# State-space stage: y gathered turned and one step later, part of the C product on GpSimd, normalisation on ScalarE, residual on TensorE

## The edit

In the state-space stage alone: (1) `collect` takes h as the stationary operand and the identity as the moving one, in 16 transposes of 128 columns instead of four matmuls of 512, and stands one step later; `y_ps` and `zs` so hold tokens on the partitions, `project_z` computes z in that layout, and the gated result is turned back by 16 transposes (`gated`) that ScalarE copies out (`take_g`). (2) For the eight state indices in SHARED, GpSimd multiplies the last quarter of h by C, for which the C rows go to DRAM and are read back to all partitions; VectorE multiplies the other three quarters. (3) ScalarE normalises x in place of GpSimd, with a bias that VectorE makes (`mean_part`). (4) TensorE adds the residual by matmuls with the identity ahead of the output projection, and ScalarE copies the sum out (`take_o`), where VectorE added. `fill` is used 22 times per chunk instead of 18, and the work of `side` and `between` is laid out anew.

```diff
+    SHARED = (0, 1, 2, 3, 4, 5, 12, 14)
...
+            def load_c(i, b, n):                      # SyncE
+                c, k = 2 * i + b, SHARED.index(n)
+                wait_apart(sp, s_prst, 32 * (c + 1), s_w)
+                wait_apart(sp, s_hp, NP * c + k - RC + 1, s_w)
+                sp.dma_start(cc[:, k % RC, :], c_dram[b, n:n + 1, :].partition_broadcast(P)
+                             ).then_inc(s_c[k % RC], 16)
...
-            def norm_apply(c):                        # GpSimd
-                    last = nc.gpsimd.tensor_scalar(xn[:, t, :], xn[:, t, :], mv[:, t, 0:1], rs[:, t:t + 1],
-                                                   ALU.subtract, ALU.mult)
...
+            def times_c(c, n):                        # GpSimd, behind bx of step n + 4
+                k = SHARED.index(n)
+                wait(pool, s_c[k % RC], 16 * ((NP // RC) * c + k // RC + 1))
+                wait(pool, s_sv, NS * c + n + 1)
+                nc.gpsimd.tensor_tensor(h[:, n % HR, KI - 1, :], h[:, n % HR, KI - 1, :], cc[:, k % RC, :], ALU.mult
+                                        ).then_inc(s_hp, 1)
...
+            def normalize(c, t):                      # ScalarE
+                wait(act, s_mr, c + 1)
+                last = nc.scalar.activation(xn[:, t, :], xn[:, t, :], ACT.Identity, bias=mr[:, t:t + 1],
+                                            scale=rs[:, t:t + 1])
+            def take_o(c, half):
+                wait(act, s_full, fill_O(c, half) + 1)
+                nc.scalar.copy(flat(xres[:, 2 * half:2 * half + 2, :]), fill[:, :]).then_inc(s_free, 1)
+            def take_g(c, b, d):
+                wait(act, s_full, fill_G(c, d) + 1)
+                nc.scalar.copy(turned(b, d), fill[:, :].rearrange("p (t q) -> p t q", t=TT)).then_inc(s_free, 1)
...
+                if n in (5, 6) and has_prev:          # ScalarE, side
+                    take_g(c - 1, 1 - b, 2 * n - 10)
+                if n in (7, 8) and two:
+                    normalize(c + 2, 2 * n - 14)
+                    normalize(c + 2, 2 * n - 13)
+                    if n == 14:
+                        take_conv(c + 2, b, 0)
...
+            def turn_back(bank, b, d):                # TensorE
+                for t in range(TT):
+                    last = nc.tensor.transpose(bank[:, t * P:(t + 1) * P], zs[:, b, t, d * P:(d + 1) * P], ident[:, :])
+                return last
...
                 for t in (2 * half, 2 * half + 1):    # project_out
+                    nc.tensor.matmul(fill[:, (t % 2) * DM:(t % 2 + 1) * DM], ident[:, :], xres[:, t, :],
+                                     start=True, stop=False)
...
-            def collect(n):
+            def collect(c, n):
                 for d in range(KI):
-                    last = nc.tensor.matmul(y_ps[:, d, :], ident[:, :], h[:, n % HR, d, :],
-                                            start=False, stop=(n == NS - 1))
+                    if n in SHARED and d == KI - 1:
+                        wait(pe, s_hp, NP * c + SHARED.index(n) + 1)
+                    for t in range(TT):
+                        last = nc.tensor.matmul(y_ps[:, t, d * P:(d + 1) * P], h[:, n % HR, d, t * P:(t + 1) * P],
+                                                ident[:, :], is_transpose=True, start=False,
+                                                stop=(n == NS - 1 and d == KI - 1))
...
-                    if n in (12, 13, 14):
-                        convolve(c + 2, n - 12)
+                    if n == 14:
+                        convolve(c + 2, 0)
+                        convolve(c + 2, 1)
+                    if n == 15:
+                        convolve(c + 2, 2)
...
-            def residual(c, half):                    # VectorE, twice per chunk
-                nc.vector.tensor_tensor(flat(xres[:, 2 * half:2 * half + 2, :]), fill[:, :],
-                                        flat(xres[:, 2 * half:2 * half + 2, :]), ALU.add).then_inc(s_free, 1)
+            def mean_part(c):
+                wait(dve, s_rs, c + 1)
+                nc.vector.scalar_tensor_tensor(mr[:, :], mv[:, :, 0], -1.0, rs[:, :], ALU.mult, ALU.mult
+                                               ).then_inc(s_mr, 1)
...
+                mine = KI - 1 if n in SHARED else KI  # VectorE, times_c
+                nc.vector.tensor_tensor(h[:, n % HR, 0:mine], h[:, n % HR, 0:mine],
+                                        c_ps[:, None, :].to_broadcast([P, mine, CH]), ALU.mult
                                         ).then_inc(s_hc, 1)
```

More of the change, by code:

```diff
@@ L63, in ssm_stage @@
     RB = 4
+    RC = 2
+    SHARED = (0, 1, 2, 3, 4, 5, 12, 14)
+    NP = len(SHARED)
+    assert NP % RC == 0 and BR == RB
     NR = NS + 1
@@ L99, in ssm_stage @@
         rs = sb("rs", [P, TT])
+        mr = sb("mr", [P, TT])
         xT = sb("xT", [P, KM, CH])
@@ L109, in ssm_stage @@
         p1 = sb("p1", [NR, CH], BF16)
-        zs = sb("zs", [P, 2, KI, CH])
+        zs = sb("zs", [P, 2, TT, DI])
         dt = sb("dt", [P, 2, KI, CH])
@@ L120, in ssm_stage @@
         xres = sb("xres", [P, TT, DM])
-        y_ps = ps("y_ps", [P, KI, CH])
+        cc = sb("cc", [P, RC, CH])
+        y_ps = ps("y_ps", [P, TT, DI])
         dA = ps("dA", [P, 2, CH])
@@ L137, in ssm_stage @@
         s_rs = sem("s_rs")
+        s_mr = sem("s_mr")
         s_xn = sem("s_xn")
@@ L168, in ssm_stage @@
         s_hc = sem("s_hc")
+        s_hp = sem("s_hp")
+        s_c = [sem(f"s_c{k}") for k in range(RC)]
         s_ys = sem("s_ys")
@@ L174, in ssm_stage @@
         FIRST = 25
-        EACH = 18
+        EACH = 22
         def known(c, value):
@@ L183, in base @@
             if known(c, NC - 1):
-                return base(NC - 2) + 9
-            return EACH * c + FIRST - 2
+                return base(NC - 2) + 13
+            return EACH * c + FIRST + 16 - EACH
         def after_out(c):
-            return 3 if known(c, 0) else 5
+            return 3 if known(c, 0) else 9
         def fill_T(c, k):
@@ L219, in fill_dt, with fill_G @@
             return fill_rows(c) + 1
-        def fill_O(c, half):
[L222 to L226, removed]
+        def fill_G(c, d):
+            if known(c, NC - 1):
+                return base(NC - 1) + 6 + d
+            if known(c, NC - 2):
+                return base(NC - 1) + d
+            return base(c + 1) + 3 + d
+        def fill_O(c, half):
+            return fill_G(c, KI) + half
         def fill_Z(c, d):
@@ L231, in fill_Z @@
             return base(c - 1) + after_out(c - 1) + d
+        end_banks = (fill[:, :], c_ps[:, :], dA[:, 0, :], dA[:, 1, :])
         def tokens(c, i, b):
@@ L315, in chunk @@
                         load_b(*nxt(i, b), n + 3 - NS)
+                    if n - RC in SHARED:
+                        load_c(i, b, n - RC)
+                    elif n - RC + NS in SHARED and has_prev:
+                        load_c(*prv(i, b), n - RC + NS)
                     if n == 2 and has_prev:
@@ L319, in chunk @@
                         store_rows(*nxt(i, b))
-                    if n == 13 and has_prev:
+                    if n == 15 and has_prev:
                         store_x1(*prv(i, b))
             every_chunk(sp, prologue, chunk)
+            for n in range(NS - RC, NS):
+                if n in SHARED:
+                    load_c(NI - 1, 1, n)
             load_res(NI - 1, 1)
@@ L393, in chunk @@
                         bb[:, n % RB, None, :].to_broadcast([P, KI, CH]), ALU.mult).then_inc(s_bx, 1)
+                    if n - BR in SHARED:
+                        times_c(c, n - BR)
+                    elif n - BR + NS in SHARED and has_prev:
+                        times_c(c - 1, n - BR + NS)
                     if n == 6 and has_next:
                         rest(c + 1, 1 - b)
-                    if n == 8 and has_two(i):
-                        norm_apply(c + 2)
                     if n == 9 and has_next:
@@ L409, in _ @@
             every_chunk(pool, prologue, chunk)
+            for n in range(NS - BR, NS):
+                if n in SHARED:
+                    times_c(NC - 1, n)
         @block.scalar
@@ L446, in take_z, with turned @@
                 nc.scalar.copy(zs[:, b, d, :], fill[:, :]).then_inc(s_free, 1)
+            def turned(b, d):
+                return zs[:, b, :, d * P:(d + 1) * P]
+            def take_g(c, b, d):
+                wait(act, s_full, fill_G(c, d) + 1)
+                nc.scalar.copy(turned(b, d), fill[:, :].rearrange("p (t q) -> p t q", t=TT)).then_inc(s_free, 1)
             def silu_xc(c, b):
@@ L506, in prologue @@
                 nc.scalar.activation(aneg[:, :, :], alog[:, :, :], ACT.Exp).then_inc(s_aexp, 1)
+                for t in range(TT):
+                    normalize(0, t)
                 take_xT(0, 0)
@@ L524, in prologue @@
                 second_part(0, 0)
+                for t in range(TT):
+                    normalize(1, t)
                 for d in range(KI):
@@ L532, in prologue, with between @@
```

(146 more changed lines are left out.)

22 lines of the change are left out of this document (7 added, 15 removed).

## The computation

```python
# x is [2, 2048, 256]; D_INNER = 512, 16 state indices n
def ssm(x, ...):                     # called on layernorm(x)
    x_ssm, z = split(x @ W_in.T)
    xc = silu(causal_dwconv(x_ssm, conv_w, conv_b))       # 4 taps
    dt_raw, B, C = split(xc @ W_x.T, [1, 16, 16])
    dt = softplus(dt_raw * dt_w + dt_b);  A = -exp(A_log)
    h[l] = exp(dt[l] * A) * h[l-1] + dt[l] * B[l] * xc[l]  # for each n
    y[l] = sum_n h[l, :, n] * C[l, n] + xc[l] * D_param
    return (y * silu(z)) @ W_out.T
x1 = x + ssm(layernorm(x))
# then attention (16 heads) and a top-2 mixture of 8 experts, both with rmsnorm and a residual
```

## The kernel as it stood

| what | value |
|---|---|
| time, median of 3 runs | 3472.24 us (3469.24 to 3472.93) |
| the profiled execution: its own time, its span | 3464.76 us, 3464.1 us |
| mean granted TensorE clock | 0.927 of full speed |
| busy over the whole span: PE, DVE, ACT, POOL | 85%, 71%, 54%, 30% |

### One profiled run, no edit

The page is one execution under the profiler, slowest core; times in us unless marked ns, Lnnn a source line. Parts: engine busy times, 40 slices in busy tenths (PEclk is TensorE's granted clock), DMA queues, the critical chain, the costliest instruction groups (busy, mean ns, idle before and its releaser), DMA issues. The chain is left out here.

```text
span 3464.1 us, 45140 instructions
## 1 busy us (share of the span) xinstructions
PE 2931.5 (85%) x12880; PEld 1119.1 (32%) x12881; DVE 2463.2 (71%) x2802; ACT 1877.2 (54%) x3418; POOL 1049.5 (30%) x556
## 2 busy tenths in 40 slices
PE   5799899888776869999999999999999872999990
PEld 1234344433333412222222222222222252566650
DVE  0699999999995588888887888888888364111113
ACT  3656665666542427776776767676677710222220
POOL 2888878877861610000000000000000035100006
PEclk8999999999988969999999999999999975999995
DMA  1111111111112521111111111111111036111114
GB/s 41 43 49 55 38 49 55 49 40 49 49 37 74 184 64 38 34 30 31 29 38 38 38 38 29 38 37 38 29 27 29 14 113 230 48 45 45 45 36 144
DMA packets 123092, 185.24 MB, mean 53 GB/s; under 512 B 30224, under 2 KB 77968, under 8 KB 122896
## 3 DMA queue, kind: packets, MB, share of 16 engines
q1 hardware_dynamic: 109072, 142.95, 14.6%
q0 software_dynamic: 13824, 39.86, 3.6%
HBM read 138.01 MB, written 44.43 MB: 53 GB/s over the span
## 5 line engine op out<-in xcount | busy, mean ns | idle before, releaser
L1446 DVE TENSOR_REDUCE nmh<-ring 128x2 f32<-128x1024 f32 x1024 | 1191.0, 1218 | 242.3 <-PE ring L1336 241.1
L1323 ACT ACTIVATE prob<-s_ps 128x512 f32<-128x512 f32 x2048 | 1066.9, 601 | 479.2 <-PE s_ps L1360 478.2
L767 DVE TENSOR_TENSOR_SCAN h<-dA,state,bx 128x512 f32<-128x512 f32 x512 | 618.6, 1268 | 115.3 <-ACT dA L606 114.7
L391 POOL TENSOR_TENSOR bx<-u,bb 128x2048 f32<-128x2048 f32 x128 | 578.8, 4528 | 194.2 <-DVE h L767 194.0
L1360 PE MATMUL s_ps<-qs,ks 98*128 98x512 bf16 x2048 | 600.9, 390 | 21.4 <-issue 13.7
L1372 PE MATMUL acc<-prob,vst 128*32 128x512 f32 x4096 | 557.0, 616 | 0.7 <-ACT prob L1323 0.7
L606 ACT ACTIVATE dA<-dt,aneg 128x512 f32<-128x512 f32 x512 | 348.8, 691 | 271.1 <-DVE h L767 271.0
L673 PE MATMUL y_ps<-h,ident 128*128 128x512 f32 x1024 | 491.2, 625 | 1.1 <-DVE h L774 1.1
L1336 PE MATMUL ring<-k,q 64*128 64x512 bf16 x2048 | 375.5, 398 | 106.7 <-DVE att L1470 40.2
L1311 POOL COPY vst<-v_all 128x544 f32 (+1 forms) x16 | 10.2, 641 | 1358.4 <-PE acc L1372 1358.4
L1360 PEld LDWEIGHTS s_ps<-qs,ks 98*128 98x128 bf16 x2048 | 152.7, 98 | 508.7 <-ACT prob L1323 398.8
(11 more groups left out here) (218 smaller groups left out, 2466.0 us busy)
## 6 DMA issues: line engine op xcount, KB each, us to landing
bb<-b_rows SPq DMA_DIRECT2D x128, 256.0 KB, 3.1
q<-parts SPq DMA_DIRECT2D x256, 64.0 KB, 2.1
parts<-part POOLq DMA_DIRECT2D x48, 256.0 KB, 3.1
qs<-parts SPq DMA_DIRECT2D x192, 64.0 KB, 2.9
ks<-parts SPq DMA_DIRECT2D x192, 64.0 KB, 3.0
xt<-slots_in POOLq DMA_DIRECT2D x72, 128.0 KB, 2.3
slots_out<-yt SPq DMA_DIRECT2D x72, 128.0 KB, 1.7
k<-parts SPq DMA_DIRECT2D x256, 32.0 KB, 1.9
```

Of the source, the lines that this page charges most:

```text
L391: nc.gpsimd.tensor_tensor(bx[:, n % BR], u[:, b], bb[:, n % RB, None, :].to_broadcast([P, KI, CH]), ALU.mult).then_inc(s_bx, 1)
L767: nc.vector.tensor_tensor_scan(h[:, n % HR, d, :], dA[:, d % 2, :], bx[:, n % BR, d, :], state[:, b, n, d:d + 1], ALU.mult, ALU.add).then_ ...
L1323: nc.scalar.activation(prob[:, k % PR, j, :], s_ps[:, m % SR, :], ACT.Exp, scale=SC).then_inc(s_exp, 1)
L1446: nc.vector.tensor_reduce(nmh[:, slot, t, 2 * s:2 * s + 2], ring[:, s, :, :], AX.X, ALU.max, negate=True).then_inc(s_free[s], 1)
```

## Timing with the edit

The kernel needs nearly the same time, 0.34% less.

The changed kernel takes 3460.70 us (median of 7 runs, 3453.84 to 3466.00) beside 3472.24 us of the kernel before (7 runs, 3468.13 to 3475.78). The ratio is 0.9966 with a 95% interval of 0.9953 to 0.9979: faster by 11.5 us, not by the 38 us of the forecast.

A forecast was written before the change was run, and what follows sets the result against it. VectorE was taken to bound the state-space stage; 46 us saved on it less 8 us given back on ScalarE made 38 us, so 3434 us, 8 times in 10 between 3416 and 3462 us.

The forecast's parts named there:

- What bounds the stage: State-space stage: VectorE sets the time, busy 96 to 98 us of every 100, with 20.6 us idle in 800.
- What VectorE saves: VectorE per chunk: 4.5 us from eight shorter products by C, 1.4 from residual additions, less 0.2 for bias; 46 us in all.
- TensorE gets room: TensorE's gather: 16 transposes take about 1.7 us instead of 3.60; added work costs some 6 of 27 us freed per chunk.
- the 27 us per chunk: TensorE time per chunk that the prediction took as freed by gathering with transposes; added work there uses some 6 us.
- What comes back on ScalarE: ScalarE, in the stream of exps: some 5 us more work per chunk and shorter products give back 1 us per chunk, 8 in all.
- the shorter products: VectorE's products by C, cut to three quarters, leave ScalarE less time before the next scan; priced within the 8 us given back.
- Beginning and end cancel: State-space stage: copies added at its end and slow normalisations lost at its beginning cancel, so net 0 us.
- The feared other side: Lower TensorE clock, two convolutions hold `fill` too long, ScalarE delays scans some 8 us per chunk: 3490 us; slower given 0.13.

## Review

### Why the prediction was right in direction and wrong in size

**The main cause.** Gathering y one step later took the gate (VectorE multiplies y by silu(z)) and the skip product (TensorE's matmuls of xc by D, which open the next sum of y) from step 1 of the next chunk to step 2, and VectorE then waited for ScalarE in steps 2 and 4: 42.2 us of idle time before these scans in eight chunks instead of 6.5 us. With gate and skip product put back to step 1 (and for this the last two gathers of a chunk both in step 0 of the next) and all else of the change kept, these waits fell to 5.0 us and the time from 3460.70 to 3432.83 us. The later place alone, in the kernel before, cost 34.3 us. Against the 43 us that VectorE's work fell by, that is where most of the expected gain went.

**What bounds the stage: right.** The prediction took VectorE for the bound. It is busy 92 to 98 us of every 100 between 200 and 1000 us after the change, and waits that were taken from it showed in the time: with gate and skip product put back, 27.6 us less from the first scan to the last came with 27.9 us less in the median; with the skip product alone moved ahead of the spreading of C, 15.1 us came with 10.9.

**What VectorE saves: right.** Forecast 46 us, measured 43.0 us: the product by C over three quarters took 1.73 us (estimated 1.70), the bias for ScalarE's normalisation 0.14 us (guessed 0.2), and the residual is gone from VectorE.

**TensorE gets room: right.** Sixteen transposes of 128 columns took 1.84 us from their start to the next instruction, forecast 1.7. The four matmuls of 512 columns took 3.43 us by the same measure; the 3.60 us that the prediction names are their duration, which overlaps what follows, while the 27 us per chunk that it takes as freed fit 3.43. TensorE's busy time between 400 and 500 us fell from 92.6 to 79.7 us. The Trainium skill, Perfetto Trace Analysis, section Optimizing Tensor Performance, advises to make logical transposes with the transpose and not with a standard matmul. The traces agree: in the kernel with gate and skip product put back, at a granted clock of 1.00, sixteen transposes of 128x128 float32 took 1.75 us and sixteen standard matmuls of the same shape, the skip product, 3.67 us. The gather before was no transpose; the change made one of it, and the rest of the chunk had to take over the turned layout.

**What comes back on ScalarE: the step that failed.** The prediction gave back 1 us per chunk, 8 us in all, for ScalarE's added work and the shorter products. The idle time before scans rose by 27.7 us, and mainly for another reason: the prediction gave the new place of gate and skip product no price. ScalarE's side work in step 1, two SiLUs and two table loads, lasts 6.5 us, and the gate's 2.29 us on VectorE had helped to cover it. The trace of the kernel before showed this: the gate runs beside the side work in all chunks but the first, which has no gate and in which VectorE waits 2.13 us at this place. The diff showed the gate's new place; the prediction priced what moved between engines and did not price what moved within an engine's order. The skip product, which follows the gate, then came too late for the spreading of dt, and VectorE waited for that before step 4.

Of what the prediction did name, the shorter products had a small part: where VectorE waited 2.12 us before step 2, the later place alone in the kernel before gave 1.58 us. ScalarE's own added work did not cost what was feared: with gate and skip product back in step 1 and ScalarE at 67.9 us in 100, the idle time before all scans was 14.2 us, less than the 23.9 us of the kernel before. The waits at steps 9 and 12 of the kernel before, up to 1.0 and 0.7 us per chunk, are gone.

The Trainium skill, Perfetto Trace Analysis, section Optimizing Scalar/DVE Operations, says that where ScalarE or VectorE is not saturated and still makes other engines wait, breaking up its instructions may let work finish sooner. The traces show such an engine, ScalarE at 65 us in 100 with VectorE waiting for it; what removed the wait here was the order on the other engines, and breaking up the side work was not tried.

**Beginning and end cancel: not settled.** The prediction let the slow normalisations that go from the beginning pay for the copies that come to the end. In the profiled execution after the change the first scan starts 3.3 us later and the stage's end takes 3.9 us more behind the last scan. But three executions with the same new work ahead of the first scan start it at 110.3, 115.8 and 117.9 us, and two with the old work at 110.3 and 112.5 us; the end behind the last scan takes 20.6, 23.4 and 23.4 us in the three and 19.5 and 21.5 us in the two. So a few us either way say little. The timelines do show that the normalisations on ScalarE did not shorten the beginning: the first of them stands behind an exp that waits for the weights, so that TensorE's first transposes start at 15.0 to 15.7 us instead of 12.6. And the gated result has to be turned back and copied after the last gate.

**The feared other side: did not come where it was feared.** The prediction's way to a slower kernel was a lower granted clock, at which two convolutions in one step would hold the shared PSUM bank too long. The granted clock did fall, from 0.98 to 0.95 between 400 and 500 us and from 0.88 to 0.74 between 900 and 1000 us. The scans behind the two convolutions that share a step nevertheless started without idle time, but for 1 us once in eight chunks. The clock had its part at another place: the wait before step 4 was 2.93 us where the skip product took 4.80 us at a granted clock of 0.73, and 4.25 us where it took 6.12 us at 0.56.

With gate and skip product put back the kernel takes 3432.83 us, beside a forecast of 3434 us. That the two are so close is in part luck: the idle time before scans then falls by 9.7 us where 8 us more were forecast, and the gate waits 12.5 us for the last gather, which the forecast does not have.

### What to carry to other kernels

When a change delays a step of a pipeline, list what else has to move with it, and look in the timeline before at what each moved instruction runs beside: work on the engine that sets the time can be the cover of another engine's long side work, and moving it turns that into a wait without adding any work. Price the place of instructions as well as their durations, by the stretch in which the other engine's instructions must end for the next one to start on time. When the sum of durations is right and the gain is missing, the idle time by step of the bounding engine names the place.

### What the runs showed of the hardware

In the beginning of the stage TensorE's granted clock rises at different times in different executions, and the first scan moves with it. The same four instructions of the projection of z, in the same place of the same code ahead of the first scan, in the changed kernel and in the one in which only the skip product was moved ahead of the spreading of C (start us, duration us):

```profile
82.12 3.78 PE L697 MATMUL fill<-w_in,xT 128*128 128x512 f32 x4 [0.68 <-ACT zs L489]
```

```profile
81.78 1.98 PE L697 MATMUL fill<-w_in,xT 128*128 128x512 f32 x4 [0.68 <-ACT zs L489]
```

They took 3.78 us in one execution, at a granted clock of 0.50 over their time, and 1.98 us in the other, at 1.00: about the two to one of the clock's levels of 1.2 and 2.4 GHz. TensorE had done the same work in both, and the two were 0.1 us apart when the instructions of z just before these began (77.66 and 77.59 us); in the second the clock rose at 80.7 us, in the first it stayed at the lower level until 90.6 us, and the next convolutions began 5.6 us apart (106.17 and 100.62 us). Such differences make most of the spread of 110.3 to 117.9 us in the start of the first scan, 7.6 us, two thirds of what this change gained in all.
